# An adaLN block on 8 cores: the first two modulation vectors are loaded and multiplied by blocks of output columns

### What does this kernel compute?

```python
mod = (_silu(L0_c) @ L0_wmod).reshape(L0_c.shape[0], 6, 1, -1)
sa, ca, ga, sb, cb, gb = (mod[:, 0], mod[:, 1], mod[:, 2], mod[:, 3], mod[:, 4], mod[:, 5])
ga = (2 * (ga >= 0) - 1) * jnp.maximum(jnp.abs(ga), 0.25)
gb = (2 * (gb >= 0) - 1) * jnp.maximum(jnp.abs(gb), 0.25)
h = _layernorm(x) * (1 + ca) + sa
x = x + ga * _L0_attn_ref(h, ...)
h = _layernorm(x) * (1 + cb) + sb
x = x + gb * _L0_ffn_ref(h, ...)
# _L0_attn_ref: z, x, b, c and the decay rates are columns of h @ W_in.T;
#   states = states * exp(-exp(a)) + x * b ; y = states . c + x * D
#   y = layernorm(y * silu(z)) * gamma + beta ; return y @ W_out.T
```

### What was edited?

The host lays out the `sa` and `ca` weights as four blocks, one for each 128 output columns, each holding all four contraction tiles of both vectors; a block is loaded in two halves of 256 KB. A block is multiplied with the weights as the stationary operand and the condition vector as a single moving column, which gives 128 entries of both vectors as columns, summed in PSUM. VectorE adds 0 and 1 to them and modulates that tile of h at once. The queue loads pair 0's B weights after the second block and its X weights after the third; C and Z stay behind the decay weights. On ScalarE the copies to the high parts are all made from h itself, and B's weights are split ahead of the first of them. TensorE takes pair 0's B and X high products tile by tile between the blocks, then the rates, and the halo projection before C instead of after the decay columns. Three warming matmuls are gone. The waits and semaphores that follow from this are left out of the diff where they only rename.

```diff
-            eng.wait_ge(hhi_ready, n - n % KT + HIGH_ORDER.index(n % KT) + 1)
+            eng.wait_ge(hhi_ready, n + 1 if n < KT else KT + HIGH_ORDER.index(n % KT) + 1)
...
-                if v - 2 < GA:
-                    sp.wait_ge(mod_psum, v - 1)
+                if v == GA:
+                    sp.wait_ge(mod_psum, KT // 2)
+                elif v == SB:
+                    sp.wait_ge(mod_psum, KT)
                 elif v == CB:
                     sp.wait_ge(modsum_step, KT)
                 else:
-                    sp.wait_ge(mod_psum, SB + 1)
-                sp.dma_start(w_mod_sb[v % 2][:], w_mod[v]).then_inc(wmod_loaded[v % 2], 16)
+                    sp.wait_ge(mod_psum, mod_made(SB))
+                sp.dma_start(w_mod_sb[v % 2][:], w_mod[v - GA]).then_inc(wmod_loaded[v % 2], 16)
 
...
-            for v in (SA, CA):
-                for k in range(KT):
-                    sp.dma_start(w_mod_sb[v][:, k, :], w_mod[v, :, k, :]).then_inc(wmod_first[v * KT + k], 16)
+            def load_first_mod(m):
+                for half in range(2):
+                    k = slice(half * KT // 2, (half + 1) * KT // 2)
+                    sp.dma_start(w_mod_columns[m][:, k], w_mod_first[m, :, k]).then_inc(wmod_first[2 * m + half], 16)
+
+            def load_first(piece):
+                part = slice(piece * E, (piece + 1) * E)
+                sp.dma_start(w_raw[0][:, part], w_blocks[0, :, part]).then_inc(raw_pieces[piece], 16)
+
+            load_first_mod(0)
+            load_first_mod(1)
+            load_first(B_)
+            load_first_mod(2)
+            load_first(X_)
+            load_first_mod(3)
             sp.dma_start(w_dec[:], w_decay).then_inc(dec_loaded, 16)
-            for k in range(KT):
-                part = slice(k * E, (k + 1) * E)
-                sp.dma_start(w_raw[0][:, part], w_blocks[0, :, part]).then_inc(raw_pieces[k], 16)
+            load_first(C_)
+            load_first(Z_)
             load_out_weights(0)
             load_block(1)
             load_out_weights(1)
...
-                act.wait_ge(modcol_ready, 2 * (n // KT + 1))
                 if n >= KT:
+                    act.wait_ge(modcol_ready, KT + 2)
                     act.wait_ge(zT_psum, PAIRS)
                     act.wait_ge(hlo_ready, 2)
                     act.wait_ge(hlo_pool, 2)
-                if k < 2:
+                if n < KT or k < 2:
                     h_raw_made(act, n)
                     nc.scalar.copy(hT_hi[:, k, tokens], h_raw[:, k, tokens]).then_inc(hhi_ready, 1)
...
             fetch_table(ACT.Exp)
-            act.wait_ge(mod_psum, 2)
-            nc.scalar.copy(mod_rows[:, 1, HALVES[1]], ps[6][:, HALVES[1]]).then_inc(row_act_ready, 1)
             split_high(0, B_)
+            hT_high(0, 0, 0, 0, slice(0, ROWS))
             split_high(0, X_)
-            for k in HIGH_ORDER:
+            for k in range(1, KT):
                 hT_high(k, k, k, 0, slice(0, ROWS))
...
                 if n >= KT:
-                    dve.wait_ge(modcol_ready, 4)
+                    dve.wait_ge(modcol_ready, KT + 2)
 
                     dve.wait_ge(hhi_ready, KT)
                     dve.wait_ge(hlo_pool, 2)
                     dve.wait_ge(hlo_ready, 2)
                     dve.wait_ge(a_psum, 1)
-                if k >= 2:
-                    h_high_made(dve, n)
+                    if k >= 2:
+                        h_high_made(dve, n)
                 dve.wait_ge(xnT_psum, n + 1)
...
-            dve.wait_ge(mod_psum, 1)
-            nc.vector.tensor_copy(mod_rows[:, 0, :], ps[4][:]).then_inc(row_dve_ready, 1)
-            dve.wait_ge(mod_psum, 2)
-            nc.vector.tensor_copy(mod_rows[:, 1, HALVES[0]], ps[5][:, HALVES[0]]).then_inc(row_dve_ready, 1)
-            dve.wait_ge(modcol_psum, 1)
-            nc.vector.tensor_copy(mod_col[:, 0, :], ps[7][:, P:P + KT]).then_inc(modcol_ready, 1)
-            dve.wait_ge(modcol_psum, 2)
-            nc.vector.tensor_scalar(mod_col[:, 1, :], ps[7][:, P + KT:P + 2 * KT], 1.0, None, ALU.add)\
-                .then_inc(modcol_ready, 1)
-            dve.wait_ge(modcol_ready, 2)
+            dve.wait_ge(zeroed, 9)
             for k in range(KT):
+                dve.wait_ge(mod_psum, k + 1)
+                nc.vector.tensor_tensor(mod_col[:, 0:2, k], ps[4 + k][:, 0:2], zero_one[:], ALU.add).then_inc(modcol_ready, 1)
+                dve.wait_ge(modcol_ready, k + 1)
                 modulate(k, k, k, 0, slice(0, ROWS))
-            for k in (2, 3):
-                hT_low(k, k, slice(0, ROWS))
+                if k >= 2:
+                    hT_low(k, k, slice(0, ROWS))
 
...
             keep_warm(WARM_ROWS, ps[7])
-            def mod_row(v, k):
-
-                pe.wait_ge(wmod_first[v * KT + k], 16)
-                for bank, part in ((ps[4], slice(0, E)),) if v == SA else ((ps[5], HALVES[0]), (ps[6], HALVES[1])):
-                    ins = nc.tensor.matmul(bank[k * HEADS:(k + 1) * HEADS, part], lhsT=cc_wide[:, k, :],
-                                           rhs=w_mod_sb[v][:, k, part], start=True, stop=True, skip_group_check=True)
-                if k == KT - 1:
-                    ins.then_inc(mod_psum, 1)
-
-            def mod_columns(v):
-
-                pe.wait_ge(row_dve_ready, v + 1)
-                since(pe, modcol_ready, v)
-                for m in range(KT):
-                    if v == CA and m == KT // 2:
-                        pe.wait_ge(row_act_ready, 1)
-                    ins = nc.tensor.matmul(ps[7][:, P + v * KT + m:P + v * KT + m + 1],
-                                           lhsT=mod_rows[:, v, m * P:(m + 1) * P], rhs=ones[:, 0:1],
-                                           start=True, stop=True, skip_group_check=True)
-                ins.then_inc(modcol_psum, 1)
+            def first_mod(m):
+
+                for half in range(2):
+                    pe.wait_ge(wmod_first[2 * m + half], 16)
+                    for k in range(half * KT // 2, (half + 1) * KT // 2):
+                        for v in (SA, CA):
+                            ins = nc.tensor.matmul(ps[4 + m][:, v:v + 1], lhsT=w_mod_columns[m][:, k, v, :],
+                                                   rhs=cc[:, 3, k:k + 1], start=k + v == 0, stop=k == KT - 1,
+                                                   skip_group_check=True)
+                ins.then_inc(mod_psum, 1)
 
             def first_rows(c):
                 if c < RC - 1:
@@ -1231,27 +1235,13 @@
                     if c == RC - 2:
                         ins.then_inc(xnT_psum, 1)
 
-            pe.wait_ge(silu_ready, 2)
-            mod_row(SA, 0)
-            mod_row(SA, 1)
-            mod_row(SA, 2)
+            pe.wait_ge(silu_ready, 1)
+            first_mod(0)
             first_rows(0)
             first_rows(2)
-            mod_row(SA, 3)
+            first_mod(1)
             first_rows(1)
-            mod_row(CA, 0)
-            mod_columns(SA)
-            for k in range(1, KT):
-                mod_row(CA, k)
-            mod_columns(CA)
-            keep_warm(WARM_COLUMNS, ps[5])
-
-            pe.wait_ge(dec_loaded, 16)
-            for k in range(KT):
-                h_raw_made(pe, k)
-                ins = nc.tensor.matmul(ps[6][k * HEADS:(k + 1) * HEADS, 0:ROWS], lhsT=w_dec[:, k, :],
-                                       rhs=h_raw[:, k, :], start=True, stop=True, skip_group_check=True)
-            ins.then_inc(a_psum, 1)
+            first_mod(2)
...
-            def first_projections():
-
-                def at(mat, k):
-                    return slice(mat * E + k * P, mat * E + (k + 1) * P)
-
-                for mat, bank in ((B_, 0), (X_, 1)):
-                    high_made(pe, 0, mat)
-                    low_made(pe, 0, mat)
-                    for k in HIGH_ORDER:
-                        h_high_made(pe, k)
-                        nc.tensor.matmul(ps[bank][:, 0:OWN], lhsT=w_hi[0][:, at(mat, k)], rhs=hT_hi[:, k, HALO:],
-                                         start=k == HIGH_ORDER[0], stop=False)
-                        nc.tensor.matmul(ps[bank][:, 0:OWN], lhsT=w_lo[0][:, at(mat, k)], rhs=hT_hi[:, k, HALO:],
-                                         start=False, stop=False)
-                    if mat == B_:
-                        rate_rows()
-                for mat, bank, done in ((B_, 0, bT_psum), (X_, 1, xT_psum)):
-                    for k in HIGH_ORDER:
-                        h_low_made(pe, k)
-                        ins = nc.tensor.matmul(ps[bank][:, 0:OWN], lhsT=w_hi[0][:, at(mat, k)], rhs=hT_lo[:, k, HALO:],
-                                               start=False, stop=k == HIGH_ORDER[-1])
-                    ins.then_inc(done, 1)
+            def first_high(mat, bank, k_tiles):
+
+                high_made(pe, 0, mat)
+                low_made(pe, 0, mat)
+                for k in k_tiles:
+                    h_high_made(pe, k)
+                    for w in (w_hi, w_lo):
```

(71 more changed lines are left out.)

### Where does the old version spend its time?

How to read it: one execution, slowest core, us unless ns; L and a number is a source line. 1 busy time by engine, 2 the same in 40 slices (tenths; PEclk the granted TensorE clock), 3 DMA queues, 4 the chain that set the end, 5 groups by cost and what they waited for, 6 DMA issues and landing times.

```text
span 277.2 us, 6201 instructions; the slowest of 8 cores (276.1 to 277.3 us)
## 1 busy us (share of the span) xinstructions
PE 265.2 (96%) x2084; PEld 232.7 (84%) x2084; DVE 202.2 (73%) x445; ACT 151.3 (55%) x336; POOL 165.9 (60%) x157
## 2 busy tenths in 40 slices
PE   6979999999999999999999999999999989999991
PEld 6555888989989889898998989989977979998980
DVE  5718688888988878788796776866857955776733
ACT  4426655555555554574655645656575357676620
POOL 7009497595786854859569577495697035435230
PEclk9999999999999999999999999999999999999999
DMA  5998187935446986363542746657416702675002
GB/s 153 214 330 291 36 254 219 290 86 201 135 99 163 220 222 164 70 169 122 169 157 76 219 128 109 167 165 139 112 68 153 208 21 77 170 208 154 4 4 82
DMA packets 15253, 41.76 MB, mean 151 GB/s; under 512 B 1840, under 2 KB 6128, under 8 KB 12912
## 3 DMA queue, kind: packets, MB, share of 16 engines
q1 hardware_dynamic: 15216, 41.30, 54.5%
HBM read 40.74 MB, written 0.56 MB: 149 GB/s over the span
## 4 chain that ended last, share of the span: by engine, by line
PE 89%; DMA 4%; DVE 3%; SPq 1%; issue 1%; ACT 0%; DVEq 0%; ACTq 0%
PE bank L1192 18%; PE bank L1194 16%; PE bank L1193 16%; PE bank L1393 4%; DMA w_mod_sb<-w_mod_dram 4%; PE bank L1467 3%; PE bank L1474 3%; PE bank L1468 3%; PE bank L1430 3%; PE bank L1590 3%; PE bank L1595 3%; PE bank L1592 3%; PE bank L1417 3%; PE bank L1410 2%; PE bank L1199 1%; PE bank L1380 1%
## 5 line engine op out<-in xcount | busy, mean ns | idle before, releaser
L483 POOL TENSOR_TENSOR w_lo<-w_raw,w_hi 128x512 fp32r<-128x512 f32 x84 | 117.6, 1413 | 39.5 <-ACT w_hi L563 36.7
L1192 PE MATMUL bank<-hT_hi,w_hi 128*128 128x256 f32 x308 | 91.3, 296 | 0.0
L1194 PE MATMUL bank<-hT_hi,w_lo 128*128 128x256 f32 x308 | 87.1, 283 | 0.0
L1193 PE MATMUL bank<-hT_lo,w_hi 128*128 128x256 f32 x308 | 87.0, 283 | 0.0
L1192 PEld LDWEIGHTS bank<-hT_hi,w_hi 128*128 128x128 f32 x308 | 58.8, 191 | 5.2 <-issue 2.6
L563 ACT CAST w_hi<-w_raw 128x512 fp32r<-128x512 f32 x96 | 58.6, 620 | 3.5 <-DMA w_raw<-w_blocks_dram 1.8
L1193 PEld LDWEIGHTS bank<-hT_lo,w_hi 128*128 128x128 f32 x308 | 58.7, 191 | 0.6
L1194 PEld LDWEIGHTS bank<-hT_hi,w_lo 128*128 128x128 f32 x308 | 58.7, 190 | 0.0
L499 POOL TENSOR_TENSOR c_dec<-cT,e_cum 128x256 f32<-128x256 f32 x16 | 12.6, 787 | 45.9 <-ACT cT L639 43.4
L974 DVE SCALAR_TENSOR_TENSOR wb_sum<-o_raw,col,wb_sum 128x512 f32<-128x512 f32 x16 | 20.8, 1298 | 0.5
L850 DVE TENSOR_TENSOR w_lo<-w_raw,w_hi 128x512 fp32r<-128x512 f32 x12 | 13.4, 1121 | 8.6 <-ACT w_hi L563 8.6
(11 more groups left out here) (208 smaller groups left out, 558.3 us busy)
## 6 DMA issues: line engine op xcount, KB each, us to landing
w_raw<-w_blocks_dram SPq DMA_DIRECT2D x14, 1024.0 KB, 6.1
w_raw<-w_blocks_dram SPq DMA_DIRECT2D x16, 512.0 KB, 5.1
o_raw<-w_out_dram SPq DMA_DIRECT2D x16, 256.0 KB, 5.6
w_mod_sb<-w_mod_dram SPq DMA_DIRECT2D x4, 1024.0 KB, 10.0
cum_b<-cum_rows_scratch SPq DMA_DIRECT2D x30, 128.0 KB, 8.0
w_mod_sb<-w_mod_dram SPq DMA_DIRECT2D x8, 256.0 KB, 9.3
w_raw<-w_blocks_dram SPq DMA_DIRECT2D x8, 256.0 KB, 8.8
xin<-x_dram SPq DMA_DIRECT2D x3, 256.0 KB, 4.6
```

Of the source, the lines that this page charges most:

```text
L483: nc.gpsimd.tensor_tensor(w_lo[m % 2][:, part], w_raw[m % 2][:, part], w_hi[m % 2][:, part].bitcast(F32), ALU.subtract).then_inc(wlo_pool, 1)
L1192: nc.tensor.matmul(bank, lhsT=hi_l, rhs=hi_r, start=start, stop=False)
L1193: nc.tensor.matmul(bank, lhsT=hi_l, rhs=lo_r, start=False, stop=False)
L1194: return nc.tensor.matmul(bank, lhsT=lo_l, rhs=hi_r, start=False, stop=stop)
```

### How long did it take before?

| quantity | before |
|---|---|
| time, median of 3 | 280.25 us |
| span of the profiled execution | 277.2 us (slowest of 8 cores; 276.1 to 277.3) |
| TensorE matmuls busy | 265.2 us, 96% |
| TensorE weight loads busy | 232.7 us, 84% |
| VectorE busy | 202.2 us, 73% |
| ScalarE busy | 151.3 us, 55% |
| GpSimd busy | 165.9 us, 60% |
| chain that ended last | 89% TensorE, 4% DMA, 3% VectorE |
| granted TensorE clock, mean | 0.997 on the profiled core, 0.992 to 0.998 on all |
| TensorE matmuls busy, 20 to 22 us / 22 to 24 us / 34 to 36 us | 1.72 / 1.52 / 1.26 us of 2.00 |

### Did it help?

The edit cost 1.6% of the run time.

The changed kernel takes 284.72 us (median of 4 runs, 284.46 to 285.57) against 280.38 us before. The ratio is 1.0157, with a 95% interval of 1.0127 to 1.0188: it is slower by 4.3 us, where 4.0 us less were forecast.

A forecast was written before the change was run, and what follows sets the result against it. The head, where TensorE waits for data, was taken as the bound, with C's weights setting the pace; decay columns 4.0 us earlier were to reach the end whole, giving 276.3 us, range 274.8 to 278.8 us.

The forecast's parts named there:

- B's and X's weights earlier, first modulation columns by about 15 us: Head: B and X move 1.1 and 0.6 MB forward in the queue, taking about 5 to 6 us off their projections.
- C's weights set the pace, landing near 21.3 us: Head: C, issued at about 9.4 us, lands at 21.3; its low part is ready near 23.3, its projection ends near 24.9.
- Decay columns start near 25.1 us, 4.0 us earlier: Head, after the C projection: start near 25.1 instead of 29.12 us, with the scan starting about 22.3 instead of 25.97.
- Moving the halo projection ahead of C only turns TensorE work into waiting, at no cost: Before the pair steps: VectorE's chain from the decay columns is unchanged, so moving the halo product only turns work into waiting.
- The pair steps are dense, so what the head ends earlier or later reaches the end: From 35.37 us TensorE is nearly always busy, so what the head ends earlier should reach the end whole.
- The way to the other side: Head, about 12 to 30 us: clock falls, some 7 us of critical TensorE work doubles, about 283 us; slower: chance 0.06.

### Why was the prediction wrong?

The main cause of the measured outcome is TensorE's clock. The change puts 64 one-column passes (32 fp32 matmuls) into the head in place of wide row products. TensorE's granted clock then falls from 2.4 to 1.2 GHz at 12 to 18 us on every core, and stays there until 25 to 29 us. On the slowest core the head became a chain of TensorE work alone, with eight projection matmuls in 1.92 us, where they take 1.00 at the higher clock, and the pair steps began at 39.21 us instead of 35.37. Two comparisons show that this is the cause. With the same matmuls made 64 columns wide and nothing else changed, seven of the eight profiled cores kept the higher clock in the head and the kernel took 279.0 us instead of 284.72. And in one execution of one program (64 columns, halo put back) the core whose clock fell took 280.1 us while six that kept it took 273.4 to 274.4 us. The Trainium skill, "TensorE: Matmul & The Clock Gate", Part 1, has a monitor that sets the clock "based on how busy the PE has been recently", with 1.2 and 2.4 GHz as the two levels. The two levels are those of this trace. But the fall needs no idle time: with one-column products and the wait ahead of the transposes filled, TensorE was busy without a gap from 8 to 20 us by the profile, and the clock fell at 18 us. Nor were TensorE's waits up to 20 us longer in the changed kernel (0 to 1.3 us over the cores) than in the one before (0.7 to 2.0). What it issued in that time is what differs, and a full matmul column of the profile was no protection.

- **B's and X's weights earlier, first modulation columns by about 15 us:** right. B's high part began at 13.34 us instead of 20.06, the first columns were added at 12.09, and the first tile of h began at 15.82.
- **C's weights set the pace, landing near 21.3 us:** wrong. They were not waited for; ScalarE split them at 27.62 us because the rates in front of them came late. The pace was set by TensorE.
- **Decay columns start near 25.1 us, 4.0 us earlier:** the step that failed. It took every duration of TensorE at 2.4 GHz, and left the case that the new work would not keep it there to a chance of 0.06. They started at 32.96 us on the slowest core. Its sum was also loose: a scan at 22.3 us and 3.15 us from there give 25.45, not 25.1. At a held clock the start was right even so: with 64 columns and the halo put back they start at 25.00 to 25.68 us on the six cores that kept it (a scan at 23.05 us and 2.63 us from there on one of them), and the pair steps at 31.3 to 32.0 us instead of 34.0 to 35.6.
- **Moving the halo projection ahead of C only turns TensorE work into waiting, at no cost:** half of it, and the second failure. The wait did grow from 0.7 to 2.2 us, but the halo's products now also stand ahead of the decay columns, which start at 25.9 to 26.6 us with 64 columns on the seven cores that kept the clock, against 25.0 to 25.7 with the halo put back as well. And on three of the eight profiled cores, the slowest among them, the clock fell behind the wait: on that one for about 3.4 us, which loses some 1.7 us. In the kernel before, this move alone cost 2.4 us (282.64 against 280.19 us). With it put back in the changed kernel, the time was 282.74 us instead of 284.72.
- **The pair steps are dense, so what the head ends earlier or later reaches the end:** right. The slowest core started them 3.84 us later, lost about 1.7 us more in the second fall, and ended 5.3 us later by the spans (282.6 against 277.3 us).
- **The way to the other side:** one-column products and longer waits were named as what could let the clock fall, with 283 us for it, at a chance of 0.06. The products did it, and the waits in the head were not longer. Even the core that fell last, at 18 us, only equalled the spans of before (277.5 us). The profile of before bore on the chance: the row products and the warming multiplies were most of what TensorE had done between 8 and 20 us, and both replacements (one column instead of 256 or 512, no warming) pointed the same way.

Whether the new order of loads pays with products by column blocks was not measured by itself. With the old row products, the same order alone made the kernel slower (282.12 us, ratio 1.0072), as the second vector's last tile came later, and in the profiled execution one core fell behind that wait.

Both parts that lose can be mended for the most part. With 64 columns, the halo put back and the wait ahead of the transposes filled, the median was 278.72 us against 280.73 for the kernel before beside it. The three executions of nine in which every core kept a mean clock of 0.993 or more took 276.2 to 276.7 us, near the forecast of 276.3; these are picked as the best, and the best execution of the kernel before beside them took 279.75 us, which makes the rest of the change worth 3 to 3.5 us at a held clock, by estimate. Why one core falls and another does not, with nearly the same waits, stays open.

### What carries over to other kernels?

Where TensorE waits for data in a head, ask of a rewrite not only what its matmuls take but what clock they leave behind: one-column products let it fall here on every core, and 64 columns, which cost next to nothing (1.90 us for 16 passes against 1.84), held it on most. Look for slices where TensorE is full and the clock row says 5. Work that fills TensorE's wait just ahead of a dense stretch should stay there, as taking it out costs its own time and, behind the wait, part of the clock. And with a metric of the slowest of eight cores, a fall that hits one core in eight is paid in full, so look at every core's clock and not only at the profiled one's.

### What did the runs show of the hardware that was not expected?

- The number of moving columns hardly sets the pace of fp32 products that each load 128 columns of weights: at 2.4 GHz 16 passes took 1.84 us of the timeline with one column, 1.90 us with 64 and 1.95 us with 128, and their 16 weight loads took 1.87 us with one column and with 64. The Trainium skill, "TensorE: Matmul & The Clock Gate", Part 2, says that the timing of a weight load scales with its column count. The trace agrees in the direction and not in proportion: in the kernel before a load of 32 columns lasted 106 to 110 ns, and one of 128 columns 186 to 192 ns.
- The clock can fall with TensorE's matmul column full: with one-column products and the wait filled, 4.00 of 4 us were busy in each window from 8 to 20 us, and the clock was 0.72 in the last of them.
- In the kernel before with the halo moved, the clock fell behind a wait of 2.2 us on seven of eight cores; behind the same wait in the changed kernel it fell on three, and with its products 64 columns wide on five. Behind a wait of 0.7 us at the same place, in the changed kernel with the halo put back, it fell on none.
